# Mask tables built in the setup stage, and the first keys and queries of three attentions loaded head by head

## The edit

`setup` now takes over the work of `mask_tables`, whose stage is gone. It issues the gates first, then the mask as one row, the input, the mask as columns (1601 single words) and at last the context; the chain of VectorE instructions that forms the tables runs there. The stage moves into `xattn_l0`. In the first stage of each attention every head of the first group gets its own transfers of keys and queries and its own semaphore, and TensorE waits for a head when it comes to it. Of layer 2's two chunks of parts only the first is loaded so; the second comes later, with the next queries and the values. In layer 0 the mask rows are transferred head by head as well, and a new table of ones replaces the memset of the query rows. TensorE also waits for the memset of three key rows.

```diff
@@ -100,42 +100,103 @@
-def setup(nc, C, A):
...
-    with phase(nc, "loaded", "built", "cleared") as (block, loaded, built, cleared):
-        @block.sync
-        def _(sp):
-            sp.dma_start(C.xT[:, :, :], A["xT"].rearrange("(c p) t -> p c t", p=P)).then_inc(loaded, 16)
-            sp.dma_start(C.ctxT[:, :, 0:S], A["ctxT"].rearrange("(c p) t -> p c t", p=P)).then_inc(loaded, 16)
-            sp.dma_start(C.gates[:, 0:4], A["g_xattn"].partition_broadcast(P)).then_inc(loaded, 16)
-            sp.dma_start(C.gates[:, 4:8], A["g_ffn"].partition_broadcast(P)).then_inc(loaded, 16)
-            sp.wait_ge(loaded, 64)
...
+def setup(nc, C, A, M):
...
+        with phase(nc, "loaded", "gates_in", "built", "cleared", "ints_in", "step", "masks_built") as (
+                block, loaded, gates_in, built, cleared, ints_in, step, masks_built):
+            mask = A["mask"]
+
+            @block.sync
+            def _(sp):
+                sp.dma_start(C.gates[:, 0:4], A["g_xattn"].partition_broadcast(P)).then_inc(gates_in, 16)
+                sp.dma_start(C.gates[:, 4:8], A["g_ffn"].partition_broadcast(P)).then_inc(gates_in, 16)
+                sp.dma_start(row_i[:, :], mask.rearrange("(a s) -> a s", a=1)).then_inc(ints_in, 16)
+                sp.dma_start(C.xT[:, :, :], A["xT"].rearrange("(c p) t -> p c t", p=P)).then_inc(loaded, 16)
+                sp.wait_ge(step, 1)
+                with nc.allow_non_contiguous_dma("1601 mask words, once"):
+                    sp.dma_start(col_i[:, 0:KT - 1], mask[0:(KT - 1) * P].rearrange("(k p) -> p k", p=P)).then_inc(ints_in, 16)
+                    sp.dma_start(col_i[0:KLAST, KT - 1:KT], mask[(KT - 1) * P:S].rearrange("(p k) -> p k", k=1)).then_inc(ints_in, 16)
+                sp.dma_start(C.ctxT[:, :, 0:S], A["ctxT"].rearrange("(c p) t -> p c t", p=P)).then_inc(loaded, 16)
+                sp.wait_ge(loaded, 32)
+
+            @block.scalar
+            def _(act):
+                act.wait_ge(gates_in, 32)
+                act.activation(C.gates[:, :], C.gates[:, :], ACT.Tanh)
...
+            @block.vector
+            def _(dve):
+                dve.memset(col_i[:, :], 0).then_inc(step, 1)
+                dve.memset(C.ctxT[:, :, S:T], 0.0)
+                dve.memset(C.mean_w[:, :], 1.0 / D)
+                dve.memset(C.ones32[:, :], 1.0)
+                dve.memset(C.eps[:, :], LN_EPS)
+                dve.memset(M.no_maxima[:, :, :], 0.0)
+                dve.memset(M.with_padding[:, :, :], 1.0)
+                dve.wait_ge(ints_in, 48)
+                dve.tensor_copy(pad_row[:, :], row_i[:, :]).then_inc(step, 1)
+                dve.tensor_copy(M.pad_col[:, :], col_i[:, :]).then_inc(step, 1)
+                dve.wait_ge(step, 3)
+
+                dve.tensor_scalar(pad_row[:, :], pad_row[:, :], 1.0, NEG, ALU.subtract, ALU.mult).then_inc(step, 1)
+                dve.tensor_scalar(M.pad_col[:, :], M.pad_col[:, :], 1.0, NEG, ALU.subtract, ALU.mult).then_inc(step, 1)
+                dve.wait_ge(step, 5)
+                dve.tensor_copy(M.pad_parts[0:1, 0, :], pad_row[:, :]).then_inc(step, 1)
+                dve.wait_ge(step, 6)
+                dve.tensor_tensor(pad_left[:, :], pad_row[:, :], M.pad_parts[0:1, 0, :], ALU.subtract).then_inc(step, 1)
+                dve.wait_ge(step, 7)
+                dve.tensor_copy(M.pad_parts[0:1, 1, :], pad_left[:, :]).then_inc(step, 1)
+                dve.wait_ge(step, 8)
+                dve.tensor_tensor(M.pad_parts[0:1, 2, :], pad_left[:, :], M.pad_parts[0:1, 1, :], ALU.subtract)
+                dve.tensor_scalar(M.pad_col2[:, :], M.pad_col[:, :], NEG, None, ALU.subtract)
+                dve.wait_ge(built, 3)
+                for n in range(3):
+                    dve.tensor_scalar(M.neg_ident[:, n, :], C.identb[:, :], -NEG_PARTS[n], None, ALU.mult)
...
+                pool.memset(M.above[:, :], 1.0).then_inc(cleared, 1)
+                pool.memset(M.below[:, :], 1.0).then_inc(cleared, 1)
+                pool.wait_ge(cleared, 6)
...
+                pool.affine_select(out=M.above[:, :], in_=M.above[:, :], compare_op=ALU.is_gt, fill=0.0,
+                                   base=-3 * P, pattern=[[1, 3 * P + TW]], channel_multiplier=-1).then_inc(masks_built, 1)
+
+                pool.wait_ge(masks_built, 1)
+                pool.tensor_scalar(M.above[:, :], M.above[:, :], -NEG, 0.0, ALU.mult, ALU.add)
+
+                pool.affine_select(out=M.below[:, :], in_=M.below[:, :], compare_op=ALU.is_gt, fill=0.0,
+                                   base=0, pattern=[[-1, P]], channel_multiplier=1).then_inc(masks_built, 1)
@@ -665,79 +726,6 @@
...
-def mask_tables(nc, C, A, held):
...
-        with phase(nc, "ints_in", "step", "built") as (block, ints_in, step, built):
-            mask = A["mask"]
-
-            @block.sync
-            def _(sp):
-                sp.dma_start(row_i[:, :], mask.rearrange("(a s) -> a s", a=1)).then_inc(ints_in, 16)
-                sp.wait_ge(step, 1)
-                with nc.allow_non_contiguous_dma("1601 mask words, once"):
-                    sp.dma_start(col_i[:, 0:KT - 1], mask[0:(KT - 1) * P].rearrange("(k p) -> p k", p=P)).then_inc(ints_in, 16)
-                    sp.dma_start(col_i[0:KLAST, KT - 1:KT], mask[(KT - 1) * P:S].rearrange("(p k) -> p k", k=1)).then_inc(ints_in, 16)
-
-            @block.vector
-            def _(dve):
-                dve.memset(col_i[:, :], 0).then_inc(step, 1)
-                dve.wait_ge(ints_in, 48)
-                dve.tensor_copy(pad_row[:, :], row_i[:, :]).then_inc(step, 1)
-                dve.tensor_copy(M.pad_col[:, :], col_i[:, :]).then_inc(step, 1)
-                dve.wait_ge(step, 3)
-
-                dve.tensor_scalar(pad_row[:, :], pad_row[:, :], 1.0, NEG, ALU.subtract, ALU.mult).then_inc(step, 1)
-                dve.tensor_scalar(M.pad_col[:, :], M.pad_col[:, :], 1.0, NEG, ALU.subtract, ALU.mult).then_inc(step, 1)
-                dve.wait_ge(step, 5)
-                dve.memset(M.no_maxima[:, :, :], 0.0)
-                dve.tensor_copy(M.pad_parts[0:1, 0, :], pad_row[:, :]).then_inc(step, 1)
-                dve.wait_ge(step, 6)
-                dve.tensor_tensor(pad_left[:, :], pad_row[:, :], M.pad_parts[0:1, 0, :], ALU.subtract).then_inc(step, 1)
-                dve.wait_ge(step, 7)
-                dve.tensor_copy(M.pad_parts[0:1, 1, :], pad_left[:, :]).then_inc(step, 1)
-                dve.wait_ge(step, 8)
-                dve.tensor_tensor(M.pad_parts[0:1, 2, :], pad_left[:, :], M.pad_parts[0:1, 1, :], ALU.subtract)
-                dve.tensor_scalar(M.pad_col2[:, :], M.pad_col[:, :], NEG, None, ALU.subtract)
...
-    return M
...
@@ -850,6 +838,12 @@
...
+        def load_head(sp, dst, src, side, j, cols, sem, ch):
+
+            for n, pair in enumerate(chunks[ch]):
+                from_ = src[pair[side], j * dh:(j + 1) * dh, cols]
+                sp.dma_start(dst[n * dh:(n + 1) * dh, ch, j], from_).then_inc(sem, 16)
+
...
@@ -948,35 +945,50 @@
 
             @block.sync
             def _(sp):
-                load_k(sp, 0, 0, k_in)
-                if masks is not None:
-                    for slot in range(2):
+                for j in range(HG):
+                    load_head(sp, k_st[:, 0], k_scr, 1, j, slice(0, S), head_in[j], 0)
+                    load_head(sp, q_st[:, 0], q_scr, 0, j, first, head_in[j], 0)
+                    if masks is not None:
                         for part in range(3):
-                            sp.dma_start(k_st[pad_at + part:pad_at + part + 1, slot, m_chunk, :, :],
-                                         masks.pad_parts[0:1, part:part + 1, :].to_broadcast([1, HG, S])).then_inc(k_in, 16)
-                    sp.wait_ge(ones_set, 2)
-                load_q(sp, 0, 0, q_in)
-
+                            sp.dma_start(k_st[pad_at + part:pad_at + part + 1, 0, m_chunk, j, :],
+                                         masks.pad_parts[0:1, part, :]).then_inc(head_in[j], 16)
+                        sp.dma_start(q_st[m_row:pad_at, 0, m_chunk, j], masks.no_maxima[0:3, j, :]).then_inc(head_in[j], 16)
+                        sp.dma_start(q_st[pad_at:pad_at + 3, 0, m_chunk, j], masks.with_padding[0:3, j, :]).then_inc(head_in[j], 16)
+
+                later = 0
+                for ch in range(1, len(chunks)):
+                    for j in range(HG):
+                        load_head(sp, k_st[:, 0], k_scr, 1, j, slice(0, S), later_in, ch)
+                        load_head(sp, q_st[:, 0], q_scr, 0, j, first, later_in, ch)
+                        later += 2 * len(chunks[ch])
                 load_q(sp, 1, 0, later_in)
                 load_v(sp, 0, 0, later_in)
+                later += q_loads + 1
+                if masks is not None:
+                    for part in range(3):
+                        sp.dma_start(k_st[pad_at + part:pad_at + part + 1, 1, m_chunk, :, :],
+                                     masks.pad_parts[0:1, part:part + 1, :].to_broadcast([1, HG, S])).then_inc(later_in, 16)
```

(105 more changed lines are left out.)

## The program it belongs to

```python
def _L0_xattn_ref(q, k, v, v_mask, Wq, Wk, Wv):
    ...
    scores = jnp.einsum('bhqd,bhkd->bhqk', wq, wk) / jnp.sqrt(jnp.asarray(DEPTH, jnp.float32))
    vm = v_mask.astype(jnp.float32)[:, None, None, :]
    scores = scores - (1.0 - vm) * NEG
    causal = (1.0 - jnp.tril(jnp.ones((sq, sk), jnp.float32))) * NEG
    scores = scores - causal[None, None, :, :]
    probs = jax.nn.softmax(scores, axis=-1)
    out = jnp.einsum('bhqk,bhkd->bhqd', probs, wv)
    return out.transpose(0, 2, 1, 3).reshape(b, sq, LATENT)
...
x = x + jnp.tanh(g_xattn[0]) * _L0_xattn_ref(_layernorm(x, axis=-1), ctx_1024, ctx_1024, mask_BxS2_ik0, L0_xattn_Wq, L0_xattn_Wk, L0_xattn_Wv)
x = x + jnp.tanh(g_ffn[0]) * _L0_ffn_ref(_layernorm(x, axis=-1), L0_ffn_w_gate, L0_ffn_w_up, L0_ffn_w_down)
... # layers 1, 2 and 3 in the same way
```

## Where the time went without the edit

| | |
|---|---|
| time, median of 3 runs | 5466.66 us |
| time of the profiled execution | 5462.57 us |
| its span | 5460.9 us |
| busy TensorE / VectorE / ScalarE / GpSimd | 4413.0 / 3641.1 / 2201.0 / 1736.2 us |
| TensorE idle until the first queries of layer 0 landed | 42.8 us, once |
| the same in layer 1 and in layer 2 | 17.4 and 27.0 us, once each |
| mean granted TensorE clock, share of full speed | 0.881 |

### Its profile

One profiled execution on the slowest core, in us unless ns is written; L12 is line 12 of the kernel. 1 busy time (PEld: TensorE's weight loads), 2 busy tenths in 40 slices (PEclk: granted clock), 3 DMA queues, 4 the chain that ended last, 5 costly groups with the idle time before them and its releaser, 6 DMA issues. The chain is left out here.

```text
span 5460.9 us, 70878 instructions
## 1 busy us (share of the span) xinstructions
PE 4413.0 (81%) x26306; PEld 1856.5 (34%) x26306; DVE 3641.1 (67%) x5210; ACT 2201.0 (40%) x3346; POOL 1736.2 (32%) x1087
## 2 busy tenths in 40 slices
PE   5897996637899888788999899978984777677775
PEld 2232332313222336432222222234432444344443
DVE  6886887564777121347777677722245999899995
ACT  1676775202466412433555455511122333233331
POOL 0000000010000000004666566610004888688882
PEclk7898998868899889898999999998996877787777
DMA  4111010002100003242020202030024000000000
GB/s 126 27 29 25 17 28 24 0 0 67 33 16 10 20 5 108 94 148 59 20 51 20 51 20 51 20 116 0 0 82 66 7 8 9 9 8 6 9 6 21
DMA packets 198910, 193.57 MB, mean 35 GB/s; under 512 B 66603, under 2 KB 170475, under 8 KB 197944
## 3 DMA queue, kind: packets, MB, share of 16 engines
q1 hardware_dynamic: 198584, 189.25, 13.3%
HBM read 122.71 MB, written 59.89 MB: 33 GB/s over the span
## 5 line engine op out<-in xcount | busy, mean ns | idle before, releaser
L1219 ACT ACTIVATE a2e_st<-ps,fp_cols 128x512 f32<-128x512 f32 (+1 forms) x832 | 534.1, 685 | 466.1 <-PE ps L1086 465.6
L2267 ACT ACTIVATE e_heads<-ps 128x1024 f32<-128x1024 f32 (+1 forms) x416 | 403.0, 1020 | 778.7 <-PE ps L2223 778.7
L898 DVE TENSOR_REDUCE a2mx_part<-ps 128x1 f32<-128x512 f32 x1088 | 587.2, 569 | 186.3 <-PE ps L880 185.4
L1015 POOL TENSOR_TENSOR a2acc<-a2acc,a2e_st 128x1536 f32<-128x1536 f32 (+1 forms) x176 | 619.9, 3522 | 262.9 <-ACT a2e_st L1219 260.6
L2320 POOL TENSOR_TENSOR sum_a<-e_heads 128x1024 f32<-128x1024 f32 (+1 forms) x208 | 489.2, 2352 | 617.9 <-ACT e_heads L2267 617.1
L2324 POOL TENSOR_TENSOR sum_a<-sum_a 128x512 f32<-128x512 f32 (+5 forms) x624 | 509.9, 817 | 48.9
L2212 PE MATMUL ps<-q_heads,k_heads 96*128 96x128 bf16 (+1 forms) x3328 | 313.1, 253 | 252.1 <-ACT e_heads L2267 165.3
L1086 PE MATMUL ps<-a2q_st,a2k_st 128*128 128x512 f16 (+3 forms) x1664 | 484.0, 383 | 14.3 <-issue 9.4
L898 DVE TENSOR_REDUCE a0mx_part<-ps 128x1 f32<-128x512 f32 (+1 forms) x816 | 424.6, 565 | 100.1 <-PE ps L880 96.8
L2303 DVE TENSOR_TENSOR e_heads<-e_heads,ps 128x2048 f32<-128x2048 f32 (+1 forms) x208 | 475.6, 2287 | 7.2
L1111 PE MATMUL ps<-a2e_st,a2v_st 128*64 128x512 f32 (+1 forms) x1664 | 448.8, 618 | 0.0
(11 more groups left out here) (367 smaller groups left out, 6621.3 us busy)
## 6 DMA issues: line engine op xcount, KB each, us to landing
w<-in_L_ffn_w SPq DMA_DIRECT2D x16, 1024.0 KB, 7.4
a2q_st<-scr_q SPq DMA_DIRECT2D x54, 256.0 KB, 4.8
a2k_st<-scr_k SPq DMA_DIRECT2D x15, 800.5 KB, 11.2
a2v_st<-scr_v SPq DMA_DIRECT2D x5, 1664.0 KB, 19.0
scr_k<-k_part SPq DMA_DIRECT2D x32, 256.0 KB, 2.4
scr_q<-q_part SPq DMA_DIRECT2D x32, 256.0 KB, 2.4
scr_o<-a2on SPq DMA_DIRECT2D x32, 256.0 KB, 2.1
attended<-scr_o SPq DMA_DIRECT2D x4, 2048.0 KB, 17.2
```

Source lines behind the costliest of these rows:

```text
L898: last = dve.tensor_reduce(to, src, AX.X, ALU.max)
L1015: eng.tensor_tensor(a, first, e_st[0:kw, t % E_SLOTS, heads_, :], ALU.add).then_inc(mine, 1)
L1219: last = act.activation(to, src, ACT.Exp, scale=exp_scale[0:kw, :])
L2267: act.activation(e_st[0:kw, u % E_SLOTS, HP * half:HP * half + HP, :], half_unit(u, half), ACT.Exp).then_inc(exp_done, 1)
```

## Measured

Run time stayed within half a per cent, down by 0.43%.

The changed kernel takes 5444.45 us (median of six runs, 5435.48 to 5446.65) against 5466.97 us for the kernel before (six runs, 5458.78 to 5471.07): a ratio of 0.9957, 95% interval 0.9944 to 0.9970, or 16 to 31 us faster. Its profiled execution took 5438.35 us, with a span of 5436.9 us.

What follows compares the result with a forecast made beforehand. Where the change acts, latency was taken to bound the kernel, stages running one after the other. The terms -13 + 6 - 7 - 3.5 - 12 gave -29.5 us, so 5437 us, with 5425 to 5452 expected.

Steps and rivals of the forecast that it cites:

- Masks out of their stage: Mask stage between the projection and layer 0's first key transfer: its removal takes 13 us off the path.
- Setup longer by 6 us: Setup: the mask chain of about 10 us moves in, words land at 9 to 11 us, setup ends near 20.
- Layer 0 at the pace of issue: Layer 0's first stage: 17 transfers a head, about 8.5 us of issue, set the pace; 7 us saved.
- a way to a slower kernel: Layer 0's transfers cost 0.8 us each, setup ends at 25, layer 2's gain is lost: 5467 us or above.
- Layers 1 and 2 held by the memset: First scores of layers 1 and 2: the memset, no longer transfers, holds TensorE; 3.5 and 12 us saved.
- what is saved there reaches the end: Whole kernel: time saved where the change acts shortens the total in full, -29.5 us in sum.

## Afterwards

### Why the prediction was right, and where it was off

**The main cause.** The kernel got 22.5 us faster because engines that stood still between stages, waiting for tables or transfers, now wait less: a stage of mask tables that nothing ran beside is gone from the path (13.1 us less), and three attentions start their scores on one head while the others are in flight, in layer 2 with a smaller first load as well (7.2, 3.5 and 12.9 us less). A longer setup takes 6.9 us back. With the move of the masks alone the kernel took 5458.9 us against 5464.91 us before, and with the loads by heads alone 5446.89 us; with all transfers of the change kept but one wait for all four heads it took 5472.44 us (one run), slower than before. Of the 29.8 us that these stages gain in the two profiled executions, 24.0 us are left at the end.

**Masks out of their stage.** Predicted were 13 us off the path, read from words asked for 2.94 us ahead of VectorE's first conversion; the way from the projection's first product to layer 0's first key transfer went from 83.2 to 70.0 us. The size was right. Two readings behind it were not: the 2.94 us are VectorE's idle time, while the words were issued 2.7 and 2.2 us ahead of the conversion (at 84.67 and 85.14 us); and it is not that no engine works while the masks are built, as VectorE and GpSimd do, and only TensorE and ScalarE stand still. Neither changes the 13 us, as the stage's first transfer was issued 13.1 us ahead of the next stage's.

**Setup longer by 6 us.** It is 6.9 us. The step was right in kind: the chain on VectorE, about 9 us of it, follows the single words of the mask, and these wait behind the input. It was too small in one number: the words were to land at 9 to 11 us, and the chain started at 11.86 us. The second word transfer needed 4.88 us to be issued and held up the context's transfer, to 7.99 us. With the words ahead of the input the chain started at 6.19 us and setup was 4.5 us shorter, which shows that 4.5 of the 6.9 us come from the words' place in the queue. The other 2.4 us stayed; the input was then issued 2.5 us later than in the kernel before, behind the gates and the mask. The Trainium skill, in "DMA: Bandwidth & Descriptors", section "Rules for kernel authors", says that a transfer whose last dimension is not contiguous becomes one descriptor for each element; the trace agrees in that 1951 packets of under 512 bytes stand in the first 22 us, where the kernel before had 320 in its setup, with 1601 words added. The view of the kernel before:

```profile
DMA packets 832, 3.74 MB, mean 249 GB/s; under 512 B 320, under 2 KB 320, under 8 KB 576
```

**Layer 0 at the pace of issue.** Predicted were 8.5 us of issue for a head's 17 transfers and a stage 7 us shorter; the heads' scores started 8.8 to 8.9 us apart, with 1.55 to 1.74 us of waiting ahead of each of the last three, and the stage is 7.2 us shorter. TensorE's last product of these tiles ended 43.8 us after the first transfer, and 50.9 us before the change; predicted were 43.5 and 50.4 us. The start is 10.4 us earlier, and 3.2 us of that are given back by the pace. The prediction named a way to a slower kernel, by 0.8 us for each transfer and a start 12 us later; a transfer took 0.52 us (17 in 8.9 us), and setup, which was to end at 25 us on that way, ended at 21 us. At 0.8 us the first head would have been in after 13.6 us, still ahead of the 20.4 us before, so that only the end of the scores could have come later.

**Layers 1 and 2 held by the memset.** Predicted were 3.5 and 12 us; measured are 3.5 and 12.9 us, and the trace names the memset of three key rows as what released TensorE in both. In layer 2 the prediction had taken 0.9 us off, in case the memset came late or the later loads did not fit behind the scores. Neither came about: the memset started 1.4 us after the first key transfer in both kernels, and from layer 2's first scores to its main loop it took 39.2 us, against 39.0 us before. Without the separate waits layer 2 kept 6.6 us of its gain, with the first chunk of parts still loaded alone, while layers 0 and 1 were slower than before. So in layer 2 about half of the gain belongs to the new transfers, the smaller first load among them, which the prediction did not tell apart.

**What was off: that the sum reaches the end.** The prediction added the stages to -29.5 us, for 5437 us, and in the two profiled executions they add to -29.8 us. But the spans differ by 24.0 us and the medians by 22.5 us (interval 16 to 31 us). The step that failed is the sentence that what is saved there reaches the end; the sum allowed nothing for the stages in between. In those stages the changed kernel's lead over the kernel before rose by 3.9 us between layer 0's first stage and layer 1's first key transfer (13.4 to 17.3 us), fell by 3.6 us from layer 1's first scores to layer 2's first key transfer (20.8 to 17.3 us), and fell by 6.1 us from layer 2's first scores to the end (30.1 to 24.0 us).

About 1 us of the gap is seen in layer 2's main loop, behind its first stage. In the changed kernel, in the one with the loads by heads alone and in the one with the mask words issued ahead of the input, the lead grows by 0.5 to 0.7 us in the first 8 us of that loop and shrinks by 1.5 to 1.6 us by 71 us; in the two kernels whose TensorE starts after all loads there (the move of the masks alone, and one wait for all four heads) the distance changes by 0.2 us at most. The granted TensorE clock differs in the same stretch. The windows from 60 to 75 us into that loop in the kernel before and in the changed kernel (window, its length, busy time of TensorE products, weight loads, VectorE, ScalarE and GpSimd with counts, then granted TensorE clock, share of the transfer engines, GB/s):

```profile
2556.70:2571.70 15.00, 15.00 (x65) 4.21 (x61) 6.78 (x12) 9.22 (x15) 7.78 (x2) 1.00 0.24 55
```

```profile
2526.80:2541.80 15.00, 15.00 (x61) 4.02 (x57) 6.29 (x11) 8.60 (x14) 7.87 (x2) 0.90 0.24 53
```

On average it is 1.00 before and 0.90 after (0.92 and 0.93 in the other two that start head by head, 1.00 in the two that do not). The fall is one short stretch at the lower level, about 59 us into the loop; in the changed kernel:

```profile
2526.40:2529.70 3.30, 3.30 (x10) 0.43 (x6) 0.19 (x1) 1.28 (x3) 0.14 (x1) 0.50 0.26 68
```

With TensorE busy throughout, 3.3 us at half the clock fit the 1.6 us that are lost there.

Why the other 5 to 6 us of the gap were lost stays open. They are no more than what stages that are the same do by themselves. With the mask words issued ahead of the input, in a kernel that is the same as the changed one behind setup, the lead fell by 0.5 us instead of 3.6 us between layer 1's first scores and layer 2's first key transfer, and by 2.0 us instead of 6.1 us from layer 2's first scores to the end. In the profiled execution with the masks moved alone the lead over the kernel before was 6.0 us through layer 2's main loop and was lost, to 0.9 us behind, over stages that the change does not touch, though the median of ten runs is 6.0 us faster.

### What to carry to other kernels

Where stages are set apart by barriers, price a change stage by stage from the first transfer to the first product, and look at what will release the engine next: here a memset of 5.39 us took over from the transfers. Splitting a load by heads paid in layers 0 and 1 only with a wait for each part; with the same small transfers and one wait, layer 0's first stage was 16 us slower than before. Small transfers of single words that a chain needs go ahead of the large loads, not behind them (4.5 us of setup here), and of a sum of stage gains a few us can be lost or won in stages that are the same.

### What the runs showed of the hardware that was not expected

In these traces a memset is paid by the elements of one partition: 6404 elements of 16 bits on three partitions took 5.39 us (0.84 ns each), and 2048 elements on 128 partitions 1.76 us (0.86 ns each). So three rows are dearer than a full table a third as long. The Trainium skill, in "VectorE: DVE Perf Modes", section "Zero memsets can be issued as uint32 (trn2)", says that a memset takes one cycle for each element whatever the type; the trace agrees (894 elements of 32 bits on 128 partitions took 0.80 us, 0.89 ns each), and shows the form in that heading as well: the table of zeros, of the same shape, was written as 1024 words of 32 bits in 0.91 us, half the time of the table of ones.

TensorE's clock: through layer 0's first stage, where TensorE was busy for 27.6 of 35.0 us after the change and 28.6 of 31.8 us before, 0.50 of full speed was granted in both kernels, the lower of its two levels (1.2 and 2.4 GHz). In the main loop of layer 2 the first 20 us had 0.85 on average before and 0.88 after, and the stretch from 60 to 75 us had 1.00 before and 0.90 after. TensorE was busy all through both stretches in both kernels; between 40 and 60 us it was busy for 17.2 of 20 us, in both. The windows of these first 20 us, the kernel before and then the changed one:

```profile
2496.70:2516.70 20.00, 20.00 (x77) 6.37 (x79) 13.90 (x25) 11.57 (x17) 6.88 (x2) 0.85 0.97 208
```

```profile
2466.80:2486.80 20.00, 20.00 (x79) 6.26 (x79) 14.18 (x25) 11.71 (x17) 7.14 (x3) 0.88 0.96 211
```

The clock went from 0.50 to 1.00 between 4.2 and 5.0 us into this loop in the three kernels that start layer 2's scores head by head, and between 5.9 and 6.2 us in the other three. A clock that rose earlier went with a later dip, in all three. Why is not shown.
